# Gates of six tiles moved into a Mamba layer's main stage, and two 64-row convolution chunks merged into one

## What was changed

The last two chunks (64 features of B, 64 of C) become one chunk of 128, so a sequence has five chunks and its third bank holds one. The SiLU that follows splits them again, as two activations, to keep B and C on the same partitions. The gates of tiles 0 and 1 stay in front. Those of tiles 2 to 7 move into the main stage: TensorE projects the gate of tile t + 2 at the end of tile t, into bank 0, and ScalarE takes its SiLU after the square of tile t. The unchanged function `head_work` then claims the same bank 0. The counts of the semaphores follow the five chunks, and the host packs the taps in the same layout.

```diff
--- before.py
+++ after.py
@@ -51,7 +51,7 @@
 BITS0 = (E0 - 1).bit_length()
 WORD0 = 8
 LN_EPS, RMS_EPS = 1e-5, 1e-6
-CHUNKS = MC + 2
+CHUNKS = MC + 1
 RWKV, MOE0, MAMBA, MOE0B, ATTA, MOE1, ATTB, MOE1B = range(8)
 BIASED = {RWKV: 0, ATTA: 1, ATTB: 2}
 
@@ -614,33 +614,30 @@
                     pe.wait_ge(xT_ready, layer * TILES + (b + 1) * HALVES)
                     for i in range(3):
                         bk = 2 + 3 * (b % 2) + i
-                        p = claim(pe, bk, ("conv", b, i), (ms["tap"], 3 * CHUNKS * b + 2 * CHUNKS + 2 * i + 2))
-                        for j in range(2):
-                            lo = ME + (2 * i + j) * P if i < 2 else 2 * ME + j * MN
-                            m = P if i < 2 else MN
+                        chunks = range(2 * i, min(2 * i + 2, CHUNKS))
+                        p = claim(pe, bk, ("conv", b, i), (ms["tap"], 3 * CHUNKS * b + 2 * CHUNKS + chunks[-1] + 1))
+                        for ch in chunks:
+                            lo, j = ME + ch * P, ch % 2
                             for c in range(DC):
-                                ins = mm(p[0:m, j * T:(j + 1) * T], mb_in[:, c, lo:lo + m], xb_[:, c, :],
+                                ins = mm(p[:, j * T:(j + 1) * T], mb_in[:, c, lo:lo + P], xb_[:, c, :],
                                          start=(c == 0), stop=(c == DC - 1))
                         ins.then_inc(full[bk], 1)
 
-                def gates(b):
-                    for h in range(HALVES):
-                        t = b * HALVES + h
-                        p = claim(pe, TPB[h], ("gate", t), (ms["sg"], t + 1))
-                        for c in range(DC):
-                            ins = mm(p[:, :], xcols(t)[:, c, :], mb_in[:, c, 0:ME], start=(c == 0), stop=(c == DC - 1))
-                        ins.then_inc(full[TPB[h]], 1)
+                def gate(t, bk):
+                    p = claim(pe, bk, ("gate", t), (ms["sg"], t + 1))
+                    for c in range(DC):
+                        ins = mm(p[:, :], xcols(t)[:, c, :], mb_in[:, c, 0:ME], start=(c == 0), stop=(c == DC - 1))
+                    ins.then_inc(full[bk], 1)
 
                 for b in range(B - 1):
                     turn_pair(layer, b)
                     conv(b)
-                gates(0)
+                for t in range(HALVES):
+                    gate(t, TPB[t])
                 turn_pair(layer, B - 1)
                 for t in range(TILES):
                     dt_proj(layer, t)
                 conv(B - 1)
-                for b in range(1, B):
-                    gates(b)
 
                 def head_work(t):
                     b, h = t // HALVES, t % HALVES
@@ -714,6 +711,8 @@
                     outputs(t)
                     if t >= 1:
                         project(t - 1)
+                    if t + HALVES < TILES:
+                        gate(t + HALVES, TPB[0])
                     if t == TILES - 1 and eager_next(layer):
                         for k in range((EARLY_SEQ - 1) * HALVES):
                             logits0(layer + 1, k)
@@ -1042,23 +1041,22 @@
                         act.wait_ge(*filled(("conv", b, i)))
                         if i == 0 and b >= 2:
                             act.wait_ge(ms["cvs"], 2 * (b - 1))
-                        n = P if i < 2 else MN
-                        for j in range(2):
-                            ch = 2 * i + j
-                            nc.scalar.activation(hcv[0:n, b % 2, ch, :], filled_bank(("conv", b, i))[0:n, j * T:(j + 1) * T],
-                                                 ACT.Identity, bias=mb_conv[0:n, ch, TAPS:TAPS + 1],
-                                                 scale=mb_conv[0:n, ch, TAPS - 1:TAPS]).then_inc(ms["cv"], 1)
+                        for ch in range(2 * i, min(2 * i + 2, CHUNKS)):
+                            j = ch % 2
+                            nc.scalar.activation(hcv[:, b % 2, ch, :], filled_bank(("conv", b, i))[:, j * T:(j + 1) * T],
+                                                 ACT.Identity, bias=mb_conv[:, ch, TAPS:TAPS + 1],
+                                                 scale=mb_conv[:, ch, TAPS - 1:TAPS]).then_inc(ms["cv"], 1)
 
                 def convolved(b):
                     act.wait_ge(ms["tap"], 3 * CHUNKS * (b + 1))
                     nc.scalar.activation(hs[:, :, b, :], hcv[:, b % 2, 0:MC, :], ACT.Silu).then_inc(ms["cvs"], 1)
-                    nc.scalar.activation(bc[:, :, b, :], hcv[0:MN, b % 2, MC:CHUNKS, :], ACT.Silu).then_inc(ms["cvs"], 1)
-
-                def gates(b):
-                    for h in range(HALVES):
-                        t = b * HALVES + h
-                        act.wait_ge(*filled(("gate", t)))
-                        nc.scalar.activation(sg[:, t, :], filled_bank(("gate", t))[:, :], ACT.Silu).then_inc(ms["sg"], 1)
+                    for i in range(2):
+                        ins = nc.scalar.activation(bc[:, i, b, :], hcv[i * MN:(i + 1) * MN, b % 2, MC, :], ACT.Silu)
+                    ins.then_inc(ms["cvs"], 1)
+
+                def gate(t):
+                    act.wait_ge(*filled(("gate", t)))
+                    nc.scalar.activation(sg[:, t, :], filled_bank(("gate", t))[:, :], ACT.Silu).then_inc(ms["sg"], 1)
 
                 for b in range(B - 1):
                     for t in pair(b):
@@ -1066,7 +1064,8 @@
                     if b >= 2:
                         convolved(b - 2)
                     conv(b)
-                gates(0)
+                for t in range(HALVES):
+                    gate(t)
                 for t in pair(B - 1):
                     xT_copy(layer, t)
                 convolved(B - 3)
@@ -1076,10 +1075,7 @@
                 act.wait_ge(ms["spu"], 2)
                 nc.scalar.activation(sp_l, sp_u, ACT.Ln).then_inc(ms["spl"], 1)
                 conv(B - 1)
-                gates(1)
                 convolved(B - 2)
-                gates(2)
-                gates(3)
                 convolved(B - 1)
 
                 def head_work(t):
@@ -1126,6 +1122,8 @@
                         steps.after(steps.n)
                     ins = nc.scalar.activation(ysq, yf, ACT.Square, accum_out=mss[:, t:t + 1])
                     steps.mark(ins)
+                    if t + HALVES < TILES:
+                        gate(t + HALVES)
                     if t in (3, 5, 7) and eager_next(layer):
                         for k in pair((t - 3) // 2):
                             xT_copy(layer + 1, k)
...
@@ -1483,14 +1481,13 @@
                         for ch in range(CHUNKS):
-                            n = P if ch < MC else MN
                             if k == 0:
-                                dve.wait_ge(ms["cv"], CHUNKS * b + ch // 2 * 2 + 2)
+                                dve.wait_ge(ms["cv"], CHUNKS * b + min(ch // 2 * 2 + 2, CHUNKS))
...
-                            V.scalar_tensor_tensor(hcv[0:n, b % 2, ch, sh:T], src,
-                                                   mb_conv[0:n, ch, TAPS - 1 - sh:TAPS - sh], hcv[0:n, b % 2, ch, sh:T],
+                            V.scalar_tensor_tensor(hcv[:, b % 2, ch, sh:T], src,
+                                                   mb_conv[:, ch, TAPS - 1 - sh:TAPS - sh], hcv[:, b % 2, ch, sh:T],
                                                    ALU.mult, ALU.add).then_inc(ms["tap"], 1)
```

More of the change, by code:

```diff
@@ L1485, in taps @@
                         for ch in range(CHUNKS):
-                            n = P if ch < MC else MN
                             if k == 0:
-                                dve.wait_ge(ms["cv"], CHUNKS * b + ch // 2 * 2 + 2)
+                                dve.wait_ge(ms["cv"], CHUNKS * b + min(ch // 2 * 2 + 2, CHUNKS))
                             else:
                                 dve.wait_ge(ms["tap"], 3 * CHUNKS * b + CHUNKS * (k - 1) + ch + 1)
-                            src = filled_bank(("conv", b, ch // 2))[0:n, (ch % 2) * T:(ch % 2 + 1) * T - sh]
-                            V.scalar_tensor_tensor(hcv[0:n, b % 2, ch, sh:T], src,
-                                                   mb_conv[0:n, ch, TAPS - 1 - sh:TAPS - sh], hcv[0:n, b % 2, ch, sh:T],
+                            src = filled_bank(("conv", b, ch // 2))[:, (ch % 2) * T:(ch % 2 + 1) * T - sh]
+                            V.scalar_tensor_tensor(hcv[:, b % 2, ch, sh:T], src,
+                                                   mb_conv[:, ch, TAPS - 1 - sh:TAPS - sh], hcv[:, b % 2, ch, sh:T],
                                                    ALU.mult, ALU.add).then_inc(ms["tap"], 1)
@@ L2117 @@
     taps = np.concatenate([np32(L1 + "conv_w"), np32(L1 + "conv_b")[:, None]], axis=1)
-    conv = np.zeros((P, CHUNKS, TAPS + 1), f)
-    conv[:, :MC] = feature(taps[:ME])
-    conv[:MN, MC:] = taps[ME:].reshape(2, MN, TAPS + 1).transpose(1, 0, 2)
-    arrays["mb_conv"] = conv
+    arrays["mb_conv"] = feature(taps)
     arrays["mb_norm"] = column(np32(L1 + "norm_w"))
```

## The program it belongs to

```python
proj = x @ in_proj_w.T                                # 256 -> 512 gate + 640 + 8
gate, hBC, dt = jnp.split(proj, [E, E + CONV_DIM], axis=-1)
xp = jnp.pad(hBC, ((0, 0), (K - 1, 0), (0, 0)))       # K = 4 taps
conv = sum((xp[:, k:k + s, :] * conv_w[:, k] for k in range(K))) + conv_b
hBC = jax.nn.silu(conv)
h, Bm, Cm = jnp.split(hBC, [E, E + G * N], axis=-1)   # 512 + 64 + 64
dt = jax.nn.softplus(dt + dt_bias)
...
y = (Y_diag + Y_off).reshape(b, -1, NH, P) + D_res    # state-space part, 8 heads of 64
yf = y * jax.nn.silu(gate)
var = jnp.mean(yf * yf, axis=-1, keepdims=True)
yn = norm_w * (yf * jax.lax.rsqrt(var + EPS))
return yn @ out_proj_w.T
```

## Where the time went without the edit

| what | value |
|---|---|
| median of 3 runs | 928.35 us (925.17 to 928.76) |
| the profiled execution | 927.85 us, span 926.0 us |
| mean granted TensorE clock, share of full | 0.824 |
| busy in the span: TensorE / VectorE / ScalarE / GpSimd | 73% / 59% / 41% / 43% |
| first and last convolution product (L622) | 135.9 us, 175.7 us |
| first and last decay product (L671) | 187.7 us, 258.0 us |

### Profiler output for the unedited kernel

The page is one execution under the profiler, slowest core; times in us unless marked ns, Lnnn a source line. Parts: engine busy times, 40 slices in busy tenths (PEclk is TensorE's granted clock), DMA queues, the critical chain, the costliest instruction groups (busy, mean ns, idle before and its releaser), DMA issues.

```text
span 926.0 us, 18355 instructions
## 1 busy us (share of the span) xinstructions
PE 672.2 (73%) x5458; PEld 546.3 (59%) x5458; DVE 550.7 (59%) x1534; ACT 380.9 (41%) x1140; POOL 401.1 (43%) x525
## 2 busy tenths in 40 slices
PE   3487578988884959888828999257799855999700
PEld 2365455655563737787727888236678744888600
DVE  5896358656544367878663444347778864444332
ACT  2201215643211217777424555116577623555300
POOL 3511540275532454330046666475540007666374
PEclk9776679999985978999758999757899956999955
DMA  8001330000001434664104555343311002555443
GB/s 315 38 12 34 98 114 7 0 1 13 12 11 41 144 91 142 199 177 112 47 1 144 182 183 182 96 129 99 95 37 31 25 23 63 179 181 182 132 126 96
DMA packets 57161, 87.85 MB, mean 95 GB/s; under 512 B 10832, under 2 KB 45400, under 8 KB 55972
## 3 DMA queue, kind: packets, MB, share of 16 engines
q1 hardware_dynamic: 44848, 46.06, 15.6%
q0 software_dynamic: 11424, 31.21, 11.9%
q10 hardware_dynamic: 800, 9.44, 3.7%
HBM read 56.78 MB, written 29.88 MB: 94 GB/s over the span
## 4 chain that ended last, share of the span: by engine, by line
PE 46%; DVE 20%; issue 12%; POOL 7%; DMA 6%; ACT 6%; SPq 1%; DVEq 0%; ACTq 0%; POOLq 0%
PE bank L932 10%; PE bank L945 6%; PE bank L915 3%; DMA early<-grouped_y,slot 3%; PE bank L586 3%; PE bank L622 2%; PE bank L808 2%; POOL early L1964 2%; ACT late L1181 2%; POOL early L1944 2%; PE bank L778 2%; PE bank L826 2%; DVE st L1281 2%; PE bank L671 2%; ACT late L1173 2%
## 5 line engine op out<-in xcount | busy, mean ns | idle before, releaser
L1951 POOL DMA_INDIRECT late<-normed_x,tok x128 | 121.0, 946 | 64.7 <-PE bank L915 57.1
L932 PE MATMUL bank<-arena,late 128*128 x512 | 110.0, 338 | 0.1
L1812 POOL TENSOR_TENSOR rstd<-ve,neghalf 128x2 f32<-128x2 f32 (+1 forms) x28 | 21.4, 765 | 202.9 <-DVE ve L1286 202.3
L1742 DVE TENSOR_TENSOR late<-late,bank 128x96 f32<-128x96 f32 x128 | 32.5, 254 | 108.5 <-ACT late L1245 108.5
L1608 DVE TENSOR_TENSOR late<-bank,late 128x384 f16<-128x384 f32 x128 | 71.1, 555 | 26.5 <-ACT late L1181 26.2
L932 PEld LDWEIGHTS bank<-arena,late 128*128 128x128 f32 x512 | 82.5, 195 | 4.6 <-issue 1.9
L808 PE MATMUL bank<-mats,late 128*128 128x128 f32 x384 | 71.8, 300 | 12.8 <-ACT late L1173 12.2
L1964 POOL DMA_INDIRECT early<-grouped_y,slot x64 | 61.6, 963 | 42.5 <-issue 26.2
L826 PE MATMUL bank<-vt,late 128*128 128x17 bf16 x1920 | 68.6, 172 | 15.3 <-DVE late L1623 14.8
L826 PEld LDWEIGHTS bank<-vt,late 128*128 128x128 f16 x1920 | 68.3, 98 | 19.1 <-issue 16.0
L472 PE MATMUL bank<-mats,xn 128*128 128x128 f32 x128 | 31.1, 361 | 64.2 <-DVE xn L1291 53.5
(11 more groups left out here) (289 smaller groups left out, 1657.4 us busy)
## 6 DMA issues: line engine op xcount, KB each, us to landing
grouped_y<-late SPq DMA_DIRECT2D x143, 128.0 KB, 1.9
early<-q_parts SPq DMA_DIRECT2D x96, 64.0 KB, 2.2
arena<-in_gu_w ACTq DMA_DIRECT2D x4, 1536.0 KB, 7.4
normed_x<-xn SPq DMA_DIRECT2D x32, 128.0 KB, 1.8
q_parts<-late SPq DMA_DIRECT2D x16, 192.0 KB, 2.5
arena<-in_dn_w ACTq DMA_DIRECT2D x2, 1536.0 KB, 10.8
late<-normed_x,tok POOLq DMA_INDIRECT x143, 2.9
early<-in_f_w SPq DMA_DIRECT2D x1, 2048.0 KB
```

Of the source, the lines that this page charges most:

```text
L932: ins = mm(bank[2 + k][:, 0:2 * FI], xbT[:, k, i, :], gu_w[:, i, bass.ds(e, 2 * FI)], start=(i == 0), stop=(i == DC - 1))
L1951: G.indirect_dma_start(out=xb[:, j % NXB, :], out_offset=None, in_=xn_d[:], in_offset=bass.IndirectOffsetOnAxis(ap=tok[:, j:j + 1], axis=0 ...
```

## Timing with the edit

The kernel now needs 1.8% more time.

The changed kernel takes 944.86 us (median of 4 runs, 942.07 to 946.26) against 928.56 us for the kernel before on the same chip. The ratio is 1.0177, with a 95% interval from 1.0138 to 1.0215: it is slower by about 16 us. The profiled execution has a span of 944.1 us against 926.0, 18.1 us more, at a mean granted clock of 0.818 (0.824 before).

What follows compares the result with a forecast made beforehand. The prediction took chains between engines, not one engine's busy time, to bound the kernel. About 10 us gained in front and 15 us lost in the main stage gave +5 us: 933 us, range 925 to 941.

Steps and rivals of the forecast that it cites:

- tile 0's cost: Main stage, tile 0: square, table load (1.28 us), SiLU (0.59) and transposes (0.60) precede the next head, costing 3.0 us.
- The cost of the other five tiles: Main stage, other five tiles: TensorE already waits longer for VectorE, so 1.9 to 2.8 us each; all six sum to 14.8.
- The gain in the front: Ahead of the main stage: taps end near 176.6, not 182.7; last SiLU at 177, not 187.14; about 10 us gained.
- the forecast's own terms: Front: dt chain and last taps begin 4.5 us sooner; three fewer taps of some 0.4 us save 1.2 us a sequence.
- The load back to Exp: Main stage, table load after each late gate's SiLU: overlaps the segment products and should cost little.
- The way to the other side: Main stage: early square and later tiles' TensorE work hide most of SiLU's path; cost some 5 us, kernel 923; faster 0.16.

## Looking back

### Why the prediction was wrong

It forecast 933 us with a range of 925 to 941: 10 us gained in front of the main stage, 15 us lost in it. The kernel takes 944.86 us. By the profiled runs it gained 5.9 us in front and lost 20.1 us in the main stage, 14.2 us in all, which on top of 928.56 us gives 942.8, outside the range already. The direction, slower, was right and the ways of both gain and cost were there; both sizes were wrong, to the same side.

**The main cause of the measured outcome.** The late gates use PSUM bank 0, which the head transposes of the tile after the next need. TensorE claims it only when ScalarE has read the gate, and ScalarE does that behind the tile's square and a table load. So the next head had to wait for ScalarE's SiLU in each of six tiles: from tile 0's output products to tile 6's it took 86.2 us instead of 66.1. With the gates moved alone, without the merged chunk, it took the same 86.2. With the gates in bank 5 and nothing else changed, it took 76.5 us and the kernel 929.01 us, within noise of the kernel before. With the loads taken out as well (the SiLU left out) it took 68.9 us. So the wait through the bank and the loads explain 17.3 of the 20.1 us.

**The layout of tile 0's cost was right.** Forecast: square, load, SiLU and transposes before the next head, 3.0 us. Measured: output products 7.8 us apart before and 10.9 us after, 3.1 us more. The Trainium skill, *ScalarE: Activation LUTs*, "What ACT_TABLE_LOAD costs", gives a switch 1.28 us for the load and 1.38 us for a drain. The trace agrees on the load only: square and accumulator read end at 191.94, the load runs from 191.96 to 193.24, and the SiLU starts at 193.25, with no drain to be seen.

**The cost of the other five tiles was mis-sized: forecast 1.9 to 2.8 us each, 14.8 us with tile 0, against 20.1 us.** The six steps from one tile's output products to the next grew by 3.1, 6.3, 1.6, 4.0, 1.6 and 3.5 us. The largest miss is tile 1 to 2. Up to the masked C and B product the delay was 3.6 us (9.7 us behind the output products' start instead of 6.1). From there to the output products it took 6.7 us instead of 4.0, since the four decay products took 3.61 us at a granted clock of 0.51 instead of 1.82 at 1.00. TensorE had sat 3.15 us in the new wait. The prediction priced the wait and not what the engine's clock does after it. The trace before had a case of it: in tile 5's head a wait of 3.62 us and four decay products in 3.48 us. The steps of tiles 3 and 5 (4.0 and 3.5 us more) are another matter, as the decay products there were slow in both kernels (3.48 and 3.66 us before, 3.76 and 3.30 after). With bank 5 and the loads taken out they were no longer than before, within 0.5 us; how their growth splits up was not taken apart. The steps of tiles 2 and 4 were a little cheaper than forecast, because the gate product stands behind the projection there and the load runs beside it; taking all twelve loads out left these two steps unchanged, and gave 5.9 us in all and not 15.

**The gain in the front was mis-sized: 10 us against 5.9 us.** The merged chunk, its earlier taps and the last SiLU right behind them were there. The taps ended at 176.5, forecast 176.6, though the closeness is partly luck: the forecast's own terms (4.5 us, and 1.2 us for the last sequence's three taps) give 177.0, and 0.7 us of the measured gain stood ahead of the first convolution product. Counted from that product the last SiLU started 9.9 us sooner. But from that SiLU to the first output products it then took 11.2 us instead of 7.2. The step that failed is that the gates were taken as pure delay. They had also kept TensorE busy and its clock at 1.00. Without them it was idle for 4.67 us, and the next 10.2 us ran at 0.51. With the merged chunk alone and the gates still in front, that stretch took 7.4 us. Five products into the idle stretch, read by nobody, brought it to 7.4 us as well, with the gates gone. The Trainium skill, *TensorE: Matmul & The Clock Gate*, "HAM oscillation — how this bites in real kernels", describes this pattern, an engine that starts each group of products at the low clock after a wait (for data there, for another engine here). The trace agrees for the waits of 4.67 and 3.15 us, and not for the one of 2.49 us in tile 0, behind which the clock was 1.00.

**The load back to Exp was called cheap.** With the gates in bank 0 it was, since the twelve loads together weighed 5.9 us and four of those ahead of SiLU would be 5.1. With bank 5 it bound: a small exponential behind it frees bank 6, and the state product waited 1.48 us in tile 1.

**The way to the other side did not open.** The prediction let the later tiles hide most of the SiLU's path, for 923 us. They hid the load in two of six.

**What stays open.** The layers behind are unchanged and took 4.8 us longer than before in the profiled runs. Among all eight kernels that part lies between 637.1 and 645.3 us with no pattern that follows the edits (the moved gates alone have the shortest). From the first query product of the first attention layer to the first transposes of the expert layer behind it, it was 155.2 us before (333.3 to 488.5) and 160.0 us after (344.9 to 504.9), and the granted clock of its last 70 us was 0.72 before and 0.68 after, so the clock probably took part. How much of the 16 us is due to this is not settled. Nor was it tried to fill the idle stretches of the main stage, so that the clock is what made the step from tile 1 to 2 longer is read from the trace and not shown by a run.

### What to carry to other kernels

Work that is moved off a front into a loop brings its buffer and its table with it: look at who claims the bank next and when its reader comes to it, before looking at how idle the engines are. In the main stage one bank number was worth 9.7 us here, and taking out all twelve table loads 5.9. When a stretch of TensorE work is removed, ask what comes after it: if the engine now waits, price the next products at the lower clock as well, twice their time, as happened here behind waits of 3.15, 4.67 and 5.75 us. And when one profiled run is compared with another, compare the stretch ahead of the edit first: here it differed by up to 2.8 us with the same instructions.

### What the runs showed of the hardware that was not expected

- Extra products made a stretch faster. With 4.46 us of unread products in an idle stretch, the time from the last SiLU to the first output products fell from 11.2 to 7.4 us; the eight decay products in it went from 3.76 and 3.71 us for four to 1.96 us.
- Waits of 3.15, 4.67 and 5.75 us on TensorE were followed by products at a granted clock of 0.51. After a wait of 2.49 us in tile 0 the changed kernel's window was at 1.00 and its four decay products took 1.96 us; after the same 2.49 us in the kernel with filler products they took 3.31 us. A wait of that length went either way. A shorter one could be followed by the low clock too: with the merged chunk alone TensorE waited 1.27 us in tile 0, and the four decay products behind it took 3.31 us.
- The granted clock of a stretch differs between kernels that have the same instructions up to its end: 0.87 and 0.82 over the first 40 us or so of the front, for 36.0 and 38.9 us of TensorE work (the kernel before, and that with the gates alone moved).
- A load starts as soon as ScalarE's instruction before it has ended, even while the activation that needs it would still wait for its data, so a load can hide behind a late producer, as it did in tiles 2 and 4. In tile 2 the load began at 219.24, right behind the square's accumulator read, and the SiLU at 220.55, as the gate product ended.
